# Five unread TensorE products ahead of every second wait for rows of maxima in three self-attentions, and an earlier copy in the router

## What was changed

Ahead of the first exp unit of groups 0 and 2 TensorE now issues five products of 512 bf16 columns into the PSUM unit that the exp unit is about to overwrite. For that, the wait for the unit's last reader (`take`) now comes ahead of the wait for the maxima, in every exp unit. Groups 1 and 3 get no products. In the router, the front turn's list is written out in a new order: the first image's rows are transposed and copied ahead of the second image's norm, and not behind it.

```diff
@@ self-attention, TensorE @@
                             if kind == "exp":
                                 b, g, kt, hs, w = arg
+                                take(bank, A["exp_done"], n)
                                 if kt == 0 and hs[0] == 0:
+                                    if g % 2 == 0:
+                                        keep_warm(2 * bank, 5)
                                     pe.wait_ge(A[f"max_in{(g + 1) % 2}"], (2 * b + g // 2 + 1) * in_max)
-                                take(bank, A["exp_done"], n)
@@ router @@
                 whole = [("hidden", 0, 1), ("norm", 0, None), ("norm", 1, None), ("hidden", 1, 2), ("rows", 0, 0),
                          ("hidden", 2, 1), ("logits", 0, 0), ("rows", 1, 0), ("hidden", 3, 2), ("logits", 1, 0),
                          ("output", 0, 0)]
-                front = [step for step in whole if step[0] in ("norm", "rows", "logits")]
+                front = [("norm", 0, None), ("rows", 0, 0), ("norm", 1, None), ("logits", 0, 0), ("rows", 1, 0), ("logits", 1, 0)]
```

## The computation

```python
# a0: causal, biased; a1: not causal, biased, with two layer norms and gain and bias; a2: causal with ALiBi
x = x + _L0_attn_ref(_layernorm(x), ...)
x = x + _L0_xattn_ref(_layernorm(x), ctx_1024, ctx_1024, ...)
x = x + _L0_ffn_ref(_layernorm(x), ...)      # holds attention a1, then the router and the experts
x = x + _L1_attn_ref(_layernorm(x), ...)     # a2
...
# one self-attention
logits = einsum('bqhd,bkhd->bhqk', q, k)     # + mask or bias
att = softmax(logits, axis=-1)               # needs the maximum of each row of each head
out = einsum('bhqk,bkhd->bqhd', att, v)
# the router
xt = _ln(x, ln2_g, ln2_b).reshape(b * s, d)
probs = softmax(xt @ gate_w, axis=-1); expert_idx = argmax(probs, axis=-1)
coef = softmax(xt @ coef_w + coef_b, axis=-1)
```

## Where the time went without the edit

| quantity | value |
|---|---|
| median of three runs | 3004.82 us |
| profiled execution, its own time | 3008.26 us |
| span of the profile | 3006.3 us |
| PE busy | 2775.5 us, 92% |
| VectorE (DVE) busy | 1564.8 us, 52% |
| ScalarE (ACT) busy | 1098.0 us, 37% |
| GpSimd (POOL) busy | 618.6 us, 21% |
| stretches of the span | a0 about 55 to 475 us, a1 750 to 1235 us, router's front 1250 to 1276 us, a2 1965 to 2380 us |

### Its profile

The page is one execution under the profiler, slowest core; times in us unless marked ns, Lnnn a source line. Parts: engine busy times, 40 slices in busy tenths (PEclk is TensorE's granted clock), DMA queues, the critical chain, the costliest instruction groups (busy, mean ns, idle before and its releaser), DMA issues. The chain is left out here.

```text
span 3006.3 us, 39221 instructions
## 1 busy us (share of the span) xinstructions
PE 2775.5 (92%) x15306; PEld 1624.4 (54%) x15306; DVE 1564.8 (52%) x2590; ACT 1098.0 (37%) x1439; POOL 618.6 (21%) x786
## 2 busy tenths in 40 slices
PE   6999998987899998699989999899999899999999
PEld 3444544553233322366668888445555567776555
DVE  4667775876788888433111111277776454452322
ACT  2444444542555655312112222144444434331110
POOL 1333434441123221100400000212110122220000
PEclk8899999999999999799999999989999999999999
DMA  6424421200011111210135555425343100000000
GB/s 88 51 36 55 68 30 38 59 18 29 29 52 52 60 37 37 66 56 14 56 110 184 185 184 189 61 37 68 40 68 42 45 3 23 12 0 8 14 14 21
DMA packets 150861, 168.27 MB, mean 56 GB/s; under 512 B 25692, under 2 KB 137692, under 8 KB 150684
## 3 DMA queue, kind: packets, MB, share of 16 engines
q1 hardware_dynamic: 145800, 151.79, 22.7%
q0 software_dynamic: 4912, 14.42, 1.5%
HBM read 85.93 MB, written 24.90 MB: 37 GB/s over the span
## 5 line engine op out<-in xcount | busy, mean ns | idle before, releaser
L1005 DVE TENSOR_REDUCE a1Mx<-ps 128x2 f32<-128x1024 f32 x256 | 306.4, 1211 | 47.4 <-PE ps L794 42.9
L881 ACT ACTIVATE a1Pt<-ps 128x1024 f32<-128x1024 f32 x256 | 256.6, 1022 | 161.3 <-PE ps L772 161.1
L1005 DVE TENSOR_REDUCE a0Mx<-ps 128x4 f32<-128x512 f32 (+2 forms) x192 | 197.5, 1039 | 90.9 <-PE ps L754 89.6
L1005 DVE TENSOR_REDUCE a2Mx<-ps 128x4 f32<-128x512 f32 (+2 forms) x192 | 197.3, 1040 | 71.8 <-PE ps L754 71.6
L840 PE MATMUL ps<-xnT,lane 128*128 128x512 f32 x384 | 194.5, 633 | 15.5 <-DVE a0parts L1026 4.9
L881 ACT ACTIVATE a0Pt<-ps 128x1024 f32<-128x1024 f32 (+1 forms) x192 | 164.0, 879 | 114.1 <-PE ps L777 112.7
L881 ACT ACTIVATE a2Pt<-ps 128x1024 f32<-128x1024 f32 (+1 forms) x192 | 164.1, 880 | 105.3 <-PE ps L754 105.3
L2399 ACT ACTIVATE e_hT<-ps,e_b 128x256 f32<-128x256 f32 x184 | 77.1, 470 | 290.1 <-PE ps L2362 290.1
L754 PE MATMUL ps<-mask_q,identb 128*128 128x128 bf16 (+2 forms) x704 | 177.2, 252 | 0.0
L2371 PE MATMUL ps<-e_w,e_hT 128*128 128x256 f32 x736 | 165.0, 382 | 11.7 <-ACT e_hT L2399 11.7
L2362 PE MATMUL ps<-e_xsT,e_w 128*128 128x256 f32 x736 | 164.4, 382 | 2.6 <-DMA e_w<-L_ffn_W 2.6
(11 more groups left out here) (326 smaller groups left out, 5035.0 us busy)
## 6 DMA issues: line engine op xcount, KB each, us to landing
e_w<-L_ffn_W SPq DMA_DIRECT2D x46, 1024.0 KB, 7.5
a0Q<-a0parts SPq DMA_DIRECT2D x64, 128.0 KB, 4.2
a0K<-a0parts SPq DMA_DIRECT2D x64, 128.0 KB, 5.8
a1Q<-a1parts SPq DMA_DIRECT2D x128, 64.0 KB, 2.6
a1K<-a1parts SPq DMA_DIRECT2D x128, 64.0 KB, 2.6
a2Q<-a2parts SPq DMA_DIRECT2D x64, 128.0 KB, 4.2
a2K<-a2parts SPq DMA_DIRECT2D x64, 128.0 KB, 5.7
sorted_rows<-x0zeros SPq DMA_DIRECT2D x8, 768.0 KB, 4.0
```

The source lines that it names most:

```text
L881: nc.scalar.activation(to[:, hs[0]:hs[-1] + 1, 0:w], unit_view(bank, len(hs), w), ACT.Exp, scale=1.0 / math.sqrt(HD)).then_inc(A["exp_done ...
L1005: nc.vector.reduce_max(cols, unit_view(bank, len(hs), w), AX.X).then_inc(A["max_done"], 1)
```

## Measured

New time over old: 1.0034, so close to no change.

The change makes the kernel slower by a third of a per cent: ratio of the times after to those before 1.0034, 95% interval 1.0019 to 1.0049. That is about 10 us (6 to 15). The medians over 20 runs each are 3004.85 us after and 2997.89 us before, 7 us apart. The forecast was slower too: its sum came to +14 us, and its 3017 us is 12 us above the 3004.82 us of the first three runs of before. The runs of before that came later lie lower on the whole, so the base of that figure was itself 7 us too high.

The account below looks back on a forecast made before the run. It took TensorE to bound all three self-attentions. Its terms, a0 +1, a1 +3, a2 +17 and router -7, summed to +14 us, slower: 3017 us, range 3001 to 3028 us.

Parts of the forecast that it names:

- 12 us given back by the clock: In a0 and a1, half-speed falls behind gaps were to vanish: 12 us back, 10 in a0 and 2 in a1.
- the short waits in a1: In a1, short waits for readers of PSUM units were to take in half of 12 us of added products.
- Price of an insertion, forecast 1.07 us: In the self-attentions, five added products were to cost 1.07 us, at about 0.215 us each, unless an idle gap takes them in.
- a2, forecast +17 us and nothing given back: In a2, TensorE has almost no idle time, so the added products were to cost their full length, +17 us.
- a0, forecast +1 net: In a0, 17 us of products less 6 us in gaps less 10 us of clock: +1 us.
- a1, forecast +3 net: In a1, 17 us of products less 12 us taken in by waits less 2 us of clock: +3 us.
- Router, forecast -7 us: In the router, four copies and the first logits move into VectorE's 9.71 us wait; the chain ends about 7 us earlier.
- That the moved wait was the cost: In the exp units, taking the unit's reader first was to cost about 10 us; no chance given.
- That added activity costs clock: With fifteen products, added activity pulls the clock down inside a2; cost below +60 us, not following the number; no chance given.
- The strongest case for faster, 2994 us: Group 0 insertions mostly hidden by the three-unit ring, all a0 clock falls gone: about 2994 us; faster at all had 0.18.

## Afterwards

### Why the prediction was right, and where its terms were off

The main cause: products that nobody reads cost their full length where TensorE has next to no idle time, and that is so in a2, the third self-attention. With five products ahead of the first exp unit of groups 0 and 2 (an "insertion") in a2 alone the kernel was slower by 0.29% (0.10 to 0.49), about 9 us; with all of the change but those it was the same as before (ratio 0.9992, 0.9976 to 1.0007); the whole change was slower by 0.34%, about 10 us. a1, the second self-attention, costs another 7 to 8 us, and the router's new list takes back 3 to 5 us. The forecast was slower by 12 to 14 us, for the same main reason.

That the figure came so close is in part luck, as two misses cancelled. Below, "loss to low clock" is a run's span times one minus its mean granted clock, and "work" is the rest of the span. The forecast's terms amount to 26 us more work and 12 us given back by the clock. Over the runs of each kernel the work grew by 39 us and the loss shrank by 28 us. The terms that were off most are the clock in a2 (nothing given back, measured 8 us), the short waits in a1 and the router's total.

**Price of an insertion, forecast 1.07 us: held.** In a2 the next exp product starts 1.08 us after the first of the five, and an image (one row of the batch) is longer by 2.03 us for two insertions. With fifteen products in place of five an image of a1 grew by 4.31 and one of a2 by 4.32 us for 20 products, 0.216 us each. The Trainium skill, page "TensorE: Matmul & The Clock Gate", section "Wait — 56ns, not 53.3ns?", gives 215.7 ns from start to start for 512 columns at the upper clock and 426.7 ns at the lower. The traces agree with both: the insertion at 81.09 us of the trace after, at the lower level, held the next product back by 2.14 us, 0.428 us each.

```profile
81.09 2.34 PE L248 MATMUL ps<-identb 128*128 128x512 bf16 x5
83.23 1.06 PE L779 MATMUL ps<-a0Q,a0K 67*128 67x512 f16 x2
```

**a2, forecast +17 us and nothing given back: the first half held, the second missed.** The work rose by 17.0 us with products in a2 alone. But the loss to low clock fell by 7.8 us in the mean of the runs, so that the net was +9. The forecast looked at the middle of a2, where the clock is 1.00, and not at its start: in each of five traces without products there a fall of 10 to 14 us followed the first exp product, and in none of the three with products ahead of it. Another fall, 10 to 17 us ahead of that one and behind a gap of 2.7 to 2.8 us, was in the same five and missing in the same three. It stands ahead of every product added in a2, so they can't have removed it: up to there the whole change and the change without a2's products are the same program, and the latter's trace had it. So the traces don't show how much of the missing falls the products removed and how much was chance; the 7.8 us of the runs are the firmer figure.

**a0, forecast +1 net, as 17 us of products less 6 in gaps less 10 of clock: the net held.** With products in a0 alone the ratio was 1.0001 (0.9979 to 1.0022): +13 us of work (so 4 us hidden in gaps, not 6) and 14 us less lost to low clock. The gain came in two places. In four traces with untouched a0 the clock fell to the lower level once or twice in the middle of it, for 10 to 14 us each, behind gaps of 1.28 to 2.74 us ahead of group 2; in four traces with products there it was 1.00 throughout that part. And the stretch from 57 to 69 us ran at 0.50 to 0.58 in those four untouched traces, and at 1.00 from the first exp product on with products ahead of it; this gain was not in the forecast.

**a1, forecast +3 net: too low, by the term for short waits.** It was to hide 12 of 17 us. Products in a1 alone were not run. Taking the parts measured alone from the whole leaves +11 us of work for a1 and 3 us less lost to low clock, +8 net; the traces before and after show +7 from first to last exp (478.1 us to 485.0). The gaps at the DMA of the maxima did take about 6 us in (8.3 us of waits became 2.8), as forecast. Of the other 6 us, in the short waits for readers of the PSUM units, 2.5 us came, where exp products wait for VectorE (5.9 us became 3.4). The waits for ScalarE stayed at 17 us in 40 waits, most of 0.3 to 0.5 us, about four in every image and a row of them in the last. They stand at other times in the trace after but are no shorter.

**Router, forecast -7 us: its front held, the whole came out smaller.** From the end of a1 to the loop's first hidden products the front took 30.0 to 31.9 us in five traces with the old list and 24.2 to 25.6 us in three with the new one, a gain of 6 us. The forecast had the four copies and the first logits run in VectorE's wait for the second image. With the new list alone they did (the load took 5.4 us and landed 0.5 us after the last copy); in the trace of the whole change it took 4.0 us, and VectorE norms the image only 2.2 us after it landed, behind the copies. In total the new list alone measured 0.9989 (0.9971 to 1.0007), about -3 to -5 us, and the traces with it spend 258.1 to 260.1 us in the rest of the router, those without 257.0 to 258.4. Why isn't settled.

**The rivals.** That the moved wait was the cost fell: the new order of waits alone gave 0.9995 (0.9976 to 1.0014). That added activity costs clock fell too: with fifteen products in place of five the clock was 1.00 through a2 and nearly all of a1, and the loss to low clock was the smallest of all, 57 us for 88. The strongest case for faster, 2994 us, needed the insertions at group 0 hidden in a ring of three units and the falls at 84 and 434 us of the untouched a0 gone; neither happened. A fall of 3 to 10 us came between 78 and 87 us in all four traces with products in a0, where two of the four untouched ones had one of 14 us and two had none. The fall near the end of a0 stayed with five products, for 24, 24 and 7 us in three traces against 3 to 10 us in the untouched ones; why it was longer is open, and with fifteen products it was gone. The gap ahead of it comes after the inserted products and one exp unit: VectorE scales rows for 2.00 us ahead of the maxima, and TensorE then waits 1.69 us, where it waited 2.76 us before (1.40 us in two other untouched traces).

Sum of the parts as measured: a0 0, a1 +7 (from its traces), a2 +9, router -3 to -5: +11 to +13 us, where the whole change measured +10 us (6 to 15).

### What to carry to other kernels

Filler products on TensorE are a loan at 0.216 us each. They can pay only where a gap follows that they fit into and a fall of the clock follows that gap, and here even a0, which has such gaps, only came out even. So put them ahead of the gaps that the trace shows and not at every place of the same kind in the code. Here that would be group 2 in a0 and a1 and the first group of a0 and a2; that kernel was not run, and what it gives is open. Read the clock at the start of a stage as well as in its steady middle. Where runs of one kernel spread by 20 us, span x clock of each run splits off the work, in which a part of 2 to 3 us can be seen over 12 runs; the loss to low clock stays as noisy as the times.

### What the runs showed of the hardware

The granted clock fell to half behind gaps of 1.3 to 2.7 us, but not behind every one. In a0 (the first self-attention), with TensorE busy 95% of the time, falls followed gaps of 1.28 and 2.33 us in the trace before, but in other traces of the same untouched stage gaps of 1.33, 2.57 and 2.74 us were followed by a fall and gaps of 1.21, 1.61 and 2.17 us were not. Gaps of 0.66 and 0.80 us were not followed by one, but one of 0.74 us was in two traces, by a fall of 3 us. Five products ahead of a gap don't decide it either: gaps of 1.17 and 1.20 us behind them, in the trace with products in a0 alone, were followed by none, one of 1.50 us at 85 us, in the trace without products in a2, by a fall of 10 us. A fall behind a gap of over 1 us in a0 lasted 3 to 24 us, though TensorE was busy for nearly all of it (24.00 of 24.00 us at 0.51 in the trace after, from 426 to 450 us).

```profile
426.00:450.00 24.00, 24.00 (x114) 11.04 (x107) 11.73 (x18) 7.72 (x9) 6.36 (x10) 0.51 0.01 1
```

So one kernel lost different amounts from run to run: the four traces with untouched a0 lost 14, 15, 22 and 28 us there (half of the time at the lower level between the first and the last exp product). The page "TensorE: Matmul & The Clock Gate" of the Trainium skill, section "What's actually happening", says that the point of the change of level varies from run to run, as the window in which the chip watches the engine is free-running and does not restart with the kernel. The traces agree that it varies (the four figures above); no run here shows the reason.
